# Two-layer attention and expert kernel: 32 pairs and 7 single tiles in place of 28 and 15, with the first rows transposed inside the last query group

**Trace summary.** One profiled execution on the slowest core, in us unless ns is written; L12 is line 12 of the kernel. 1 busy time (PEld: TensorE's weight loads), 2 busy tenths in 40 slices (PEclk: granted clock), 3 DMA queues, 4 the chain that ended last, 5 costly groups with the idle time before them and its releaser, 6 DMA issues.

```text
span 741.0 us, 19839 instructions
## 1 busy us (share of the span) xinstructions
PE 686.8 (93%) x6400; PEld 618.5 (83%) x6400; DVE 545.1 (74%) x1311; ACT 446.2 (60%) x940; POOL 445.4 (60%) x524
## 2 busy tenths in 40 slices
PE   5999997999999899999999999799898899999993
PEld 4898876888999899999978999677677678888883
DVE  6999778767787577877668885699987676666632
ACT  6565377657777677755526887466676664454420
POOL 4578789799997797996422223034354635555363
PEclk9999999999999999999999999799999999999998
DMA  9699662464434434433179984245568655666252
GB/s 255 181 265 315 202 165 58 113 178 129 129 112 118 115 109 143 123 94 110 31 223 295 316 278 149 39 101 131 115 130 195 216 192 139 150 149 163 30 58 28
DMA packets 147015, 111.91 MB, mean 151 GB/s; under 512 B 59361, under 2 KB 137188, under 8 KB 146920
## 3 DMA queue, kind: packets, MB, share of 16 engines
q1 hardware_dynamic: 133720, 84.84, 40.9%
q0 software_dynamic: 12624, 25.35, 13.6%
q10 hardware_dynamic: 576, 0.53, 0.4%
HBM read 66.58 MB, written 40.80 MB: 145 GB/s over the span
## 4 chain that ended last, share of the span: by engine, by line
PE 42%; DVE 8%; issue 3%; ACT 2%; DMA 1%; POOL 1%; SPq 1%; POOLq 0%; DVEq 0%; ACTq 0%
PE bank L1243 11%; PE banks L1254 5%; PE bank L1043 5%; PE bank L962 4%; PE banks L987 4%; PE banks L1060 3%; PE banks L878 2%; PE bank L1133 1%; DVE rw L2031 1%; PE bank L1122 1%; PE bank L1150 1%; DVE rw L2045 1%; PE banks L1219 1%; DMA rw<-x_plus_bias 1%; PE bank L1030 1%
## 5 line engine op out<-in xcount | busy, mean ns | idle before, releaser
L987 PE MATMUL banks<-r_split,rt_split 128*128 x852 | 111.8, 285 | 4.4 <-issue 2.4
L987 PEld LDWEIGHTS banks<-r_split,rt_split 128*128 128x128 f32 x852 | 105.2, 190 | 6.0 <-issue 5.8
L2385 POOL DMA_INDIRECT ults_by_choice_and_token<-rw,y_id x71 | 81.9, 1154 | 39.1 <-ACT rw L1447 28.7
L1243 PE MATMUL bank<-r_split 128*128 128x512 f32 x384 | 89.6, 391 | 1.3 <-issue 1.1
L951 PE MATMUL bank<-wq_high_or_w_low_split,rt_split 128*128 128x256 f32 x560 | 86.8, 286 | 0.7 <-DVE rt_split L1870 0.6
L1243 PEld LDWEIGHTS bank<-r_split 128*128 128x128 f32 x384 | 71.4, 188 | 16.3 <-issue 1.9
L2333 POOL DMA_INDIRECT rows_by_expert<-rw,slots x64 | 66.1, 1032 | 31.4 <-issue 16.2
L2487 POOL DMA_INDIRECT out_x<-r,idx x32 | 50.2, 1568 | 52.9 <-DVE r L2222 45.3
L951 PEld LDWEIGHTS bank<-wq_high_or_w_low_split,rt_split 128*128 128x128 f32 x560 | 76.0, 189 | 1.2 <-DVE rt_split L1870 1.1
L1895 DVE TENSOR_TENSOR rt_split<-rw,rt_split 128x512 fp32r<-128x512 f32 x71 | 65.1, 948 | 10.7 <-ACT rt_split L1440 10.4
L1870 DVE TENSOR_TENSOR rt_split<-r,rt_split 128x512 fp32r<-128x512 f32 x56 | 49.6, 925 | 17.9 <-ACT rt_split L1369 17.8
(11 more groups left out here) (300 smaller groups left out, 1862.0 us busy)
## 6 DMA issues: line engine op xcount, KB each, us to landing
rt<-in_w SPq DMA_DIRECT2D x24, 512.0 KB, 5.0
rw<-rows_by_expert SPq DMA_DIRECT2D x71, 128.0 KB
r<-in_w SPq DMA_DIRECT2D x16, 512.0 KB, 5.6
rt<-ults_by_choice_and_token SPq DMA_DIRECT2D x32, 256.0 KB, 4.0
rw<-in_x SPq DMA_DIRECT2D x16, 256.0 KB
rw<-x_layer SPq DMA_DIRECT2D x16, 256.0 KB
x_plus_bias<-rw SPq DMA_DIRECT2D x16, 256.0 KB, 3.4
rows_layer<-rt SPq DMA_DIRECT2D x16, 256.0 KB, 3.0
```

The lines of the kernel that those rows point to most:

```text
L987: last = pe.matmul(bank[6 + t % 2][:, 0:D], hidden_T(h, t, c), w[:, ds(e2, 1), o + c * D:o + (c + 1) * D], start=n == 0, stop=n == 3 * HC - 1)
L1243: last = pe.matmul(bank[2 * (hb % 2) + k][:, :], w[:, o:o + P], x[:, s.par, c, :], start=n == 0, stop=n == 3 * DC - 1)
L2385: pool.indirect_dma_start(y0_d[:, :], bass.IndirectOffsetOnAxis(y_id[:, t:t + 1].bitcast(I32), 0), c_y[:, t % XB, :], None, bounds_check=l ...
```

**Timings so far.**

- median of 3 runs: 742.1 us (740.6, 742.1, 743.54)
- profiled execution: 742.77 us, span 741.0 us
- TensorE, VectorE, ScalarE, GpSimd busy: 93%, 74%, 60%, 60%
- mean granted TensorE clock in the profile: 0.988 of full
- the pairs, 118 to 317 us: TensorE busy 187.26 of 199 us
- the single tiles, 317 to 367 us: TensorE busy 50.00 of 50 us

**Task.**

```python
x = L0_attn_x
xn = _layernorm(x)
x = x + L0_attn(xn, ...) + L0_ffn(xn, router_w, w1, w2)   # L0_attn: no softmax, so K^T V first
xn = _layernorm(x)
x = x + L1_attn(xn, ...) + L1_ffn(xn, Wg, W1, W2, W3)     # blocks of 64; each expert picks its top 512 rows

def L0_ffn(x, router_w, w1, w2):                          # T = 4096 rows, E = 8, K = 2
    logits = einsum('btd,ed->bte', x, router_w)
    top_vals, top_idx = top_k(logits, 2)
    top_w = softmax(top_vals)
    h = square(relu(einsum('nd,edh->enh', xf, w1)))
    y = einsum('enh,ehd->end', h, w2)
    return sum_k top_w[n, k] * y[top_idx[n, k], n]
```

**Change tried.** It sets `ND` from 28 to 32, which leaves 7 single places of the same 71. The table now has two lists of segments: the full pairs of each expert and then the odd last tile of each, taken as a pair of which the second tile is empty; such an empty place is sent to one shared tile of empty rows (tile `E * SPAN`). The table's arrays grow from 8 x 71 to 16 x 71 elements. TensorE transposes the first two tiles between the two halves of the last query group and no longer ahead of it; ScalarE's and VectorE's work around that point is put in another order. In layer 1 the token weights move from VectorE to GpSimd, and the loads of the first expert's weights are issued earlier.

```diff
@@ -197,15 +196,17 @@
         prod = scratch([TOPK * GT * E])
         upto, span_e = scratch([E]), scratch([GT * E], BF16)
         end_r = sb("end_r", [P, E], I32)
-        n_i, n_f, d_pair, d_one = scratch([3 * E], I32), scratch([E]), scratch([E]), scratch([E])
-        pair_n, pair_incl, u2, s_incl = scratch([E]), scratch([E]), scratch([E + 1]), scratch([E])
+        n_i, n_f = scratch([3 * E], I32), scratch([E])
+        seg, covered, one16 = scratch([2 * E]), scratch([2 * E]), scratch([2 * E])
+        seg_incl, start, apart = scratch([2 * E]), scratch([2 * E + 1]), scratch([2 * E])
+        step_to = scratch([2 * E])
         base_f, headmask = scratch([ST0]), scratch([2, P // 2])
         top_v, top_i = scratch([NT, E]), scratch([NT, E]).bitcast(U32)
         base_i = scratch([ST0], I32)
         assert taken[0] <= 2 * DC * H, taken[0]
         taken[0] = 2 * DC * H
         taken[0] += 8 * D
-        past, past_d = scratch([E, ST0]), scratch([E, ST0])
+        past = scratch([2 * E, ST0])
         taken[0] = 2 * DC * H
         a_kr, a_t, a_v = scratch([2, 2 * D]), scratch([2 * D]), scratch([3, 2 * D])
         o = taken[0]
...
@@ -316,7 +317,7 @@
         x1_out, x1_late = [sem(f"x1_stored_{i}") for i in range(4)], sem("last_x1_stored")
         xn1_out, xb1_out = sem2("xn1_stored"), sem2("xb1_stored")
 
-        XB, ND = 4, 28
+        XB, ND = 4, 32
         T1 = 2 * ND
         NTR = ST0 - ND
         c_xg = work([XB, D], reset=True)
...
@@ -728,9 +729,9 @@
                 if u == SR // 2 + 3:
                     sp.wait_ge(wts_r, 1)
                     sp.dma_start(xg1_d.rearrange("(t p) n -> p t n", p=P)[:, :, D:ROW], s_wt).then_inc(wts_out, 16)
-                elif SR // 2 + 3 < u < SR // 2 + 6:
-                    load_w13(Step(0, 0), [u - SR // 2 - 4])
-                elif u == SR // 2 + 6:
+                elif 5 <= u < 7:
+                    load_w13(Step(0, 0), [u - 5])
+                elif u == 7:
                     load_w2(Step(0, 0))
             for t in range(NT - 6, NT):
                 store_e(Step(t // 2, t % 2), more=t < NT - 2)
...
@@ -855,6 +856,8 @@
                     pe.wait_ge(table_r, 1)
                 hi, lo = xhi_all[:, :, g * QT * P:(g + 1) * QT * P], xlo_all[:, g, :, :]
                 for r in range(DC):
+                    if g == NQ - 1 and r == 1:
+                        transpose_rows(0)
                     if g == NQ - 1 and r == 0:
                         pe.wait_ge(kvm_r, NB)
                     elif g >= 2:
...
@@ -991,8 +994,6 @@
                 last.then_inc(y_ps, 1)
 
             for g in range(3, NQ):
-                if g == NQ - 1:
-                    transpose_rows(0)
                 project(g)
                 if g - 3 in range(NB):
                     weigh_values(g - 3)
...
@@ -1182,7 +1183,7 @@
 
             def add_slots(i):
 
-                pe.wait_ge(wts_r, 1)
+                pe.wait_ge(rank1, 11)
                 pe.wait_ge(ones_r, 2 * i + 2)
                 pe.wait_ge(pid_r, i + 1)
                 pe.wait_ge(tile_f, i + 1)
...
@@ -1407,8 +1408,6 @@
             high_w2_0(0)
             for g in range(1, NQ - 1):
                 copy_q(g)
-                if g == NQ - 2:
-                    high_rows_T(0)
                 high_w2_0(g)
                 if g == 2:
                     act.wait_ge(top_de, 1)
...
@@ -1446,13 +1445,14 @@
                     act.wait_ge(y_out[t % XB], YO + 16 * (t // XB))
                 act.activation(c_y[:, t % XB, :], bank[6 + t % 2][:, 0:D], ACT.Copy).then_inc(y_sb, 1)
 
+            high_rows_T(0)
             for d in range(ND):
                 if d + 1 < ND:
                     high_rows_T(d + 1)
                 else:
                     copy_rows_T(T1)
                 if d == 0:
-                    copy_q(NQ - 1)
+                    high_w2_0(E - 1)
                 if d >= 2:
                     copy_y(2 * d - 4)
                     copy_y(2 * d - 3)
...
@@ -1460,7 +1460,7 @@
                 if d + 1 < ND:
                     high_w1(d + 1)
                 if d == 0:
-                    high_w2_0(E - 1)
+                    copy_q(NQ - 1)
                 relu0(2 * d + 1)
                 act.wait_ge(sq_r, 2 * d + 1)
                 if d >= 1:
...
@@ -1475,7 +1475,7 @@
                 if t < ST0:
                     relu0(t)
                     high0(t)
-                if t == T1 + 4:
+                if t == T1 + 1:
                     act.wait_ge(consts_b, 16 * 9)
                     act.activation(wq1_hi[:, :, :], wqkv1_s[:, :, :], ACT.Copy).then_inc(wq1_r, 1)
 
...
@@ -1831,24 +1831,40 @@
             link(dve.tensor_scalar(n_i[:, E:2 * E], n_i[:, 0:E], 7, None, ALU.logical_shift_right))
             link(dve.tensor_scalar(n_i[:, 2 * E:3 * E], n_i[:, 0:E], 8, None, ALU.logical_shift_right))
             link(dve.tensor_copy(n_f, n_i[:, E:2 * E]))
-            link(dve.tensor_copy(pair_n, n_i[:, 2 * E:3 * E]))
-            link(dve.tensor_scalar(pair_n, pair_n, 2.0, None, ALU.mult))
-            link(dve.tensor_tensor_scan(pair_incl, one8[:, :], pair_n, 0.0, ALU.mult, ALU.add))
-            link(dve.tensor_tensor(u2[:, 0:E], pair_n, pair_incl, ALU.subtract))
-            link(dve.tensor_scalar(u2[:, 0:E], u2[:, 0:E], float(T1), 0.0, ALU.add, ALU.max))
-            link(dve.tensor_tensor(u2[:, 0:E], u2[:, 0:E], pair_n, ALU.min))
-            link(dve.memset(u2[:, E:E + 1], 0.0))
-            link(dve.tensor_tensor(d_one, n_f, u2[:, 0:E], ALU.subtract))
-            link(dve.tensor_tensor_scan(s_incl, one8[:, :], d_one, float(T1), ALU.mult, ALU.add))
-            link(dve.tensor_tensor(d_one, u2[:, 1:E + 1], n_f, ALU.subtract))
-            link(dve.tensor_scalar(d_one, d_one, float(SPAN), None, ALU.add))
-            link(dve.tensor_scalar(d_pair, pair_n, -1.0, float(SPAN), ALU.mult, ALU.add))
-            for lo, hi, incl, d in ((0, T1, pair_incl, d_pair), (T1, ST0, s_incl, d_one)):
-                link(dve.tensor_tensor(past[:, :, lo:hi], over_mid(iota_t[:, lo:hi], E), over_last(incl, hi - lo), ALU.is_ge))
-                link(dve.tensor_tensor(past_d[:, :, lo:hi], past[:, :, lo:hi], over_last(d, hi - lo), ALU.mult))
-            link(dve.tensor_reduce(base_f, past_d.rearrange("p e t -> p t e"), AX, ALU.add))
+
+
+
+            link(dve.tensor_scalar(seg[:, 0:E], n_i[:, 2 * E:3 * E], 2.0, None, ALU.mult))
+            link(dve.tensor_tensor(seg[:, E:2 * E], n_f, seg[:, 0:E], ALU.subtract))
+            link(dve.tensor_scalar(seg[:, E:2 * E], seg[:, E:2 * E], 2.0, None, ALU.mult))
+            link(dve.tensor_tensor_scan(seg_incl, one16, seg, 0.0, ALU.mult, ALU.add))
+            link(dve.tensor_tensor(covered, seg, seg_incl, ALU.subtract))
+            link(dve.tensor_scalar(covered, covered, float(T1), 0.0, ALU.add, ALU.max))
+            link(dve.tensor_tensor(covered, covered, seg, ALU.min))
+            link(dve.tensor_copy(start[:, E:2 * E], seg[:, 0:E]))
+            for part, lo, hi in (("pairs", 0, T1), ("singles", T1, ST0)):
+                if part == "singles":
+                    link(dve.tensor_copy(start[:, 0:E], covered[:, 0:E]))
+                    link(dve.tensor_tensor(seg, seg, covered, ALU.subtract))
+                    link(dve.tensor_scalar(seg[:, E:2 * E], seg[:, E:2 * E], 0.5, None, ALU.mult))
+                    link(dve.tensor_tensor_scan(seg_incl, one16, seg, float(T1), ALU.mult, ALU.add))
+                link(dve.tensor_tensor(step_to, start[:, 1:2 * E + 1], start[:, 0:2 * E], ALU.subtract))
+                link(dve.tensor_tensor(step_to, step_to, seg, ALU.subtract))
+                link(dve.tensor_tensor(step_to, step_to, apart, ALU.add))
+                link(dve.tensor_tensor(past[:, :, lo:hi], over_mid(iota_t[:, lo:hi], 2 * E), over_last(seg_incl, hi - lo),
+                                       ALU.is_ge))
+                link(dve.tensor_tensor(past[:, :, lo:hi], past[:, :, lo:hi], over_last(step_to, hi - lo), ALU.mult))
+            link(dve.tensor_reduce(base_f, past.rearrange("p e t -> p t e"), AX, ALU.add))
             link(dve.tensor_tensor(base_f, base_f, iota_t[:, :], ALU.add))
-            link(dve.tensor_scalar(base_f[:, T1:ST0], base_f[:, T1:ST0], u2[:, 0:1], -float(T1), ALU.add, ALU.add))
+            link(dve.tensor_scalar(base_f[:, T1:ST0], base_f[:, T1:ST0], start[:, 0:1], -float(T1), ALU.add, ALU.add))
+
+            empty = past[:, E, 0:T1]
+            link(dve.tensor_tensor(covered[:, 0:E], n_f, span_e[:, 0:E], ALU.add))
+            link(dve.tensor_tensor(past[:, 0:E, 0:T1], over_mid(base_f[:, 0:T1], E), over_last(covered[:, 0:E], T1),
+                                   ALU.is_equal))
+            link(dve.tensor_reduce(empty, past[:, 0:E, 0:T1].rearrange("p e t -> p t e"), AX, ALU.max))
+            link(dve.scalar_tensor_tensor(empty, base_f[:, 0:T1], -float(E * SPAN), empty, ALU.add, ALU.mult))
+            link(dve.tensor_tensor(base_f[:, 0:T1], base_f[:, 0:T1], empty, ALU.subtract))
```

(20 more changed lines are left out.)

**Outcome.** Slower: a run takes 0.51% more time than it did.

The changed kernel takes 747.92 us (median of 19 runs, 744.57 to 751.08) against 744.07 us for the kernel before in the same comparison (19 runs, 740.6 to 748.06): a ratio of 1.0051, 95% interval 1.0032 to 1.0070. It is slower, by about 3.8 us. The kernel before was itself 2 us over the 742.1 us of its first three runs.

The account below looks back on a forecast made before the run. It took TensorE to bound the kernel where the change acts. Terms: -2.2 us for the shape, -1 to -2 around the hand-over, +2 to +3 for the table, about -1 us: 741.0 us, range 736.5 to 746.0.

Parts of the forecast that it names:

- the first pair 2 to 3 us later: At the first pair of expert tiles: VectorE's longer table makes it start 2 to 3 us later than 118.65.
- the table: On VectorE: wider masks and sum, two more passes and some seven small operations, estimated at 6 us more.
- taken back by the wait for the exponential: On VectorE after the table: about 3.4 us of the added work disappears in the wait for the exponential that follows.
- The prediction's three terms: On VectorE ahead of the first pair: 6 us more table, about 3.4 us of it hidden, one more low part about 1.2.
- The gains of 1 to 2 us around the hand-over: Before and in the first pairs: TensorE's 1.57 us transpose stall goes; about 1 us made good in 5.7 us idle.
- The shape's gain of 1.8 to 2.3 us: On TensorE's expert tiles: eight singles, 27.5 us, become four pairs, 25.2 to 25.7 us; about 2 us gained.
- The way to 746 us: In the query groups: ScalarE waits for the late table, TensorE stalls the full 6 us, nothing made good; 746 us.
- The changes in layer 1 touch nothing that TensorE waits for: In layer 1: the changes there were said not to affect anything TensorE waits for.
- The point itself: For the whole kernel: the forecast time of 741.0 us, about 1 us faster.

**Why the prediction was wrong.**

Times here count from the start of the table on VectorE. The low part of a tensor is what its rounding left over, and VectorE forms it. The hand-over is the point where TensorE goes from the query groups to the first pair of expert tiles.

**The main cause.** The kernel became slower because the new table makes VectorE's queue 6.9 us longer (from its start to the write of the expert numbers, 9.3 us before and 16.2 after) at a point where the last input of the first pair, the low part of its rows, still stands behind it in that queue. TensorE then idles for 4.83 us, the first pair starts 5.3 us late, and at the end of the experts the delay is 3.2 us. With the new table alone, on the kernel before with its 28 pairs and its order, the time rose by a ratio of 1.0056 (1.0031 to 1.0080), as much as with the whole change (1.0051, 1.0032 to 1.0070). With the new order alone it did not rise (0.9991, 0.9970 to 1.0013). With all of the change, but the first rows' low part formed ahead of two low parts of the second weights on VectorE, it was back at 1.0006 (0.9979 to 1.0034), and with the subtraction ahead of the exponential moved up as well, at 1.0000 (0.9981 to 1.0019). These two kernels have the new shape too, and so its gain. The mechanism was in the prediction; the size of this term was not, and 741.0 us with a range up to 746.0 missed 747.92. The forecast was 1 us faster, and the kernel became 3.8 us slower.

**The step that failed: "the first pair 2 to 3 us later".** It came 5.3 us later, 33.4 us after the table's start and not 28.1. The account on VectorE, between the two traces:

- the table: +6.9 us, where 6 had been estimated from the widths. The two masks took 1.23 us each for 1024 elements (0.63 for 448) and the sum 2.25 us for 1136 elements (1.22 for 568); the estimate was nearly right.
- taken back by the wait for the exponential: 2.6 us (the low parts begin 19.65 us after the start in place of 15.29), where 3.4 had been counted on. The wait itself fell from 3.41 to 0.34 us, but a few small instructions around it got longer: the subtraction ahead of it took 0.59 us in place of 0.22.
- two low parts of the second weights right ahead of the rows, where there was one: 3.40 us in place of 1.47, so 1.9 us more, where 1.2 had been said.
- the first five low parts of the second weights slower: 7.57 us in place of 6.31, 1.3 us. This was not in the sum at all.
- taken back by a wait for ScalarE that is gone: 0.8 us.

Together that is 6.7 us, and the rows' low part comes 6.8 us later, of which 1.5 us had been slack (it stood 2.3 us ahead of the first pair, and now 0.8). That leaves 5.3 us. The prediction's three terms make 3.8 us, which less this slack, that it did not state, fits its 2 to 3. All three put the pair too early (by 0.9, 0.8 and 0.7 us), and two terms, +1.3 and -0.8, were missing.

**The gains of 1 to 2 us around the hand-over did not show: "the first transpose no longer stalls TensorE", 1.57 us, and about 1 us that the early pairs were to make good in their idle time.** The transposes did run without a wait, but TensorE then stood before the same VectorE queue; a wait taken away ahead of a longer one gives nothing. With the new order and the old table it did give something: the first pair stood at 27.6 us in place of 28.1. On the new table the order costs instead: with 28 pairs the first pair stood at 31.6 us in the old order and at 33.3 in the new one. And the early pairs did not make the delay good: the transpose that follows the 28th pair's was 6.3 us late (225.9 and 219.6 us after the table's start). From the first pair's start to the second's it took 7.5 us (125.20 to 132.68) and 5.9 us before (118.67 to 124.59). Part of that ran at the lower clock: the idle time of 4.83 us is followed by granted clock 0.50, which is 1.2 of 2.4 GHz (busy time by windows, the granted clock after the five engines):

```profile
125.00:126.00 1.00, 0.80 (x5) 0.83 (x6) 1.00 (x3) 0.00 (x0) 0.87 (x2) 0.73 0.22 50
126.00:127.00 1.00, 1.00 (x6) 1.00 (x6) 0.95 (x1) 0.00 (x0) 0.96 (x1) 0.50 0.00 0
127.00:128.00 1.00, 1.00 (x7) 1.00 (x6) 0.00 (x0) 0.08 (x1) 1.00 (x2) 0.50 0.00 0
```

The clock is not all of it: with the rows' low part formed earlier the two starts are 7.5 us apart as well (121.16 to 128.69), at granted clock 1.00, since the second weights' low parts then stand ahead of the second pair and TensorE waits 2.25 us for it.

What part of the 3.8 us the clock has is not settled. The mean granted clock of an execution had a median of 0.989 in the kernel before (31 executions, 0.985 to 0.991), 0.988 with the new table alone (10, 0.983 to 0.991) and 0.984 with the whole change (21, 0.978 to 0.988), whose trace, at 0.987, is one of its highest. So the table alone made the kernel as slow at nearly the clock of the kernel before, but the changed kernel usually runs more at the lower clock than its trace shows.

**The shape's gain of 1.8 to 2.3 us was right in kind and somewhat low.** From the 28th pair's end to the last transpose the last 15 places took 52.1 us as singles and 49.0 us as four pairs and seven singles. A pair there takes about 6.15 us and a single 3.44. Every trace with 32 pairs shows 49.0 to 49.2 us and every one with 28 pairs 51.8 to 52.1 us. It leaves the last transpose 3.2 us late and not 6.3. That this gain also shows in the time is not settled: with the whole change but 28 pairs the ratio was 1.0056 (1.0031 to 1.0081), too near to 1.0051 for these intervals.

**The way to 746 us, that ScalarE waits for the late table and TensorE stalls behind it, came near the slowdown (3.9 us over 742.1) by another mechanism; that is luck.** ScalarE did wait 4.14 us for the table. With the subtraction moved ahead of the table that wait was gone, yet the first pair came only 0.8 us sooner, TensorE waiting 4.53 us for VectorE. So ScalarE's wait is not what sets the first pair. Some 2 us of time went away with it all the same (ratio 1.0022, 0.9996 to 1.0047), in the traces mostly in a wait for a store of results that varies between them; that part stays open. With the rows' low part moved ahead of two others instead, ScalarE still waited 3.49 us, yet the ratio was back at 1.0006.

**"The changes in layer 1 touch nothing that TensorE waits for" held:** 368.70 us before and 369.22 us after from the end of the experts on.

**The point itself** was set from 742.1 us, three runs; over 19 the kernel before had a median of 744.07 us. That is 2 us of the miss, and enough to put 747.92 us outside the range; the direction would have been wrong from either base.

**What to carry to other kernels.**

Cost a longer computation at the place where the engine's queue hands over to the bounding engine: walk that queue, instruction by instruction, to the last input that the next stage needs, and count what stands ahead of it. A queue that has slack before a change (here 1.5 us) becomes the path when 7 us are put into it, and one line put earlier in it (the rows' low part, which brought the first pair 3.5 us sooner and the time 3.3 us down) can be worth more than the work saved elsewhere. A gain in tiles or steps can be read from their pace in the trace, but it is lost in the time when the hand-over ahead of them comes later by more.

**What the runs showed of the hardware.**

VectorE's subtractions of two 128x1024 operands got slower beside GpSimd's elementwise work. Before the change four of them began while GpSimd issued scatters, at 1216 to 1224 ns; after it, four that began between 111.4 and 115.8 us took 1397 to 1762 ns, next to GpSimd's products on the query tiles (one line of VectorE's instructions by source, ns as least, median and most, before from 105 to 110 us and then after; then GpSimd's own timeline after):

```profile
L1786 DVE TENSOR_TENSOR r_split<-r,r_split x4: 1216/1218/1224, 105.8 to 109.3; 128x1024 fp32r<-128x1024 f32 x4
```

```profile
L1786 DVE TENSOR_TENSOR r_split<-r,r_split x4: 1397/1621/1762, 111.4 to 115.8; 128x1024 fp32r<-128x1024 f32 x4
```

```profile
109.77 0.75 POOL L2386 TENSOR_TENSOR rw<-r,rw 128x256 f32<-128x256 f32 x1
...
113.31 1.52 POOL L2386 TENSOR_TENSOR rw<-r,rw 128x256 f32<-128x256 f32 x1 [0.17 <-POOL r L2390]
...
121.55 1.70 POOL L2386 TENSOR_TENSOR rw<-r,rw 128x256 f32<-128x256 f32 x1
```

GpSimd's product took 0.75 us nearly alone and 1.52 to 1.70 us beside VectorE's subtractions, so both lose. All five subtractions took 6.31 us before and 6.32 us with the new order alone, and 7.57 us both in the changed kernel and with the new table alone. The Trainium skill says in SBUF — State Buffer, Who interferes with whom, that a VectorE instruction with two SBUF inputs contends with a GpSimd instruction that reads SBUF, and in the section Summary: rules for kernel authors that the second one to issue then blocks until the first finishes. The trace agrees as far as it goes: with both in flight VectorE's instructions are 0.2 to 0.5 us longer and GpSimd's 0.8 to 1.0 us, each by less than the other takes alone. No run here took GpSimd's work away, so that this is the cause of the 7.57 us in place of 6.31 us is argued and not shown.

The clock followed the idle time, but not by its length alone. Ahead of the first pair TensorE stood for 4.83 us in the changed kernel, for 4.53 us with the earlier exponential and for 3.29 us in the changed kernel with 28 pairs, and each time the first pair began at granted clock 0.50, the lower of the two levels. With the table alone it stood for 3.20 us at the same point, and the clock stayed at 1.00. In the changed kernel with 28 pairs the low clock lasted from about 126 to 132 us, twice as long as the 3 us of the changed kernel (granted clock behind the five engines; first that kernel, then the table alone):

```profile
126.00:128.00 2.00, 1.74 (x8) 1.77 (x9) 2.00 (x3) 0.00 (x0) 1.78 (x3) 0.50 0.39 102
128.00:130.00 2.00, 2.00 (x11) 2.00 (x11) 0.18 (x2) 0.60 (x1) 1.92 (x4) 0.50 0.00 0
130.00:132.00 2.00, 2.00 (x11) 1.91 (x10) 0.78 (x1) 0.15 (x1) 1.83 (x3) 0.50 0.04 8
```

```profile
123.00:125.00 2.00, 1.46 (x12) 1.49 (x13) 2.00 (x3) 0.00 (x0) 1.92 (x3) 1.00 0.24 66
125.00:127.00 2.00, 2.00 (x17) 1.95 (x16) 0.82 (x2) 0.84 (x2) 1.83 (x3) 1.00 0.04 8
```

So a late hand-over can cost more than its wait, and two waits of nearly the same length, 3.29 and 3.20 us, need not cost the same.
